# A message pass and an attention pass over a graph: node update moved into the message loop, node numbers for the comparison in PSUM, split maxima in one matmul

## What was changed

The update works on two windows (256 nodes) at a time, inside rows 100 to 156 of the message loop, with its own small buffers that take the place of the opening's edge pieces. The inverse roots of both layer norms are a chain of small operations on VectorE in place of one operation on GpSimd, and the other GpSimd work of the update goes to VectorE. `psT`, `psH` and `psA` have one PSUM bank each instead of two. The node numbers that the one-hot comparison reads stand in a PSUM bank in both passes. In the attention pass the three bf16 pieces of the maxima are columns of one matmul and a reduction on VectorE adds them; the sums' start values are loaded from `Htab`, and ScalarE waits for that load.

```diff
+FETCH, MEAN, HIDE, NORM, SECOND, TURN, HEADS, KEEP = 100, 101, 102, 103, 104, 105, 106, 107
...
-            message_pass(nc, t, k, Btab, lambda *a: sb(*a, ctx=ctx), sem, ctx)
-        with ExitStack() as ctx:
-            update_phase(nc, t, k, hTkeep, x1keep, Htab, flagrows, lambda *a: sb(*a, ctx=ctx), sem, ctx)
+            message_pass(nc, t, k, Btab, Htab, hTkeep, x1keep, flagrows, lambda *a: sb(*a, ctx=ctx), sem, ctx)
...
+def lay_iota(dve, psI, k):
+
+    words = lambda a: a.rearrange("p n c -> p (n c)").bitcast(F32)
+    return dve.tensor_copy(words(psI[:, :, :]), words(k["iota_nc"][:, :, :]))
...
+    for row in range(NG):
+        body(row, valid, updates)
+    with eng.Fori(NG, FETCH) as row:
+        body(row, always, never)
+    for row in range(FETCH, KEEP + 2):
+        body(row, valid, updates)
+    with eng.Fori(KEEP + 2, NS // 2) as row:
+        body(row, always, always)
+    for row in range(NS // 2, rows):
+        body(row, valid, updates)
...
-    psT = [ctx.enter_context(nc.psum_tensor(f"p_psT{u}", [P, C, P], BF16)) for u in range(2)]
-    psZ = [ctx.enter_context(nc.psum_tensor(f"p_psZ{u}", [P, C, H], F32)) for u in range(2)]
-    psA = [ctx.enter_context(nc.psum_tensor(f"p_psA{u}", [P, 512], F32)) for u in range(2)]
-    psH = [ctx.enter_context(nc.psum_tensor(f"p_psH{u}", [P, 512], F32)) for u in range(2)]
+    bank = lambda name, shape, dt=F32: ctx.enter_context(nc.psum_tensor(f"p_ps{name}", shape, dt))
+    psT, psH, psI = bank("T", [P, C, P], BF16), bank("H", [P, 512]), bank("I", [P, P, C], BF16)
+    psZ = [bank(f"Z{u}", [P, C, H]) for u in range(2)]
+    psAA, psX, psY = bank("A", [P, 512]), bank("X", [P, 512]), bank("Y", [P, 512])
+    psA = [psAA[:, u * (H + 1):(u + 1) * (H + 1)] for u in range(2)]
+    psW = psAA[:, 136:136 + 2 * HO].rearrange("p (w f) -> p w f", w=2)
...
+            def update_mean(q):
+                here = k["agg"][:, bass.ds(2 * q, 2), :]
+                if due(2 * q):
+                    dve.wait_ge(s_mean, 2 * q)
+                dve.wait_ge(s_agg, 2 * q + 197)
+                dve.tensor_scalar(cnt[:, 0, :], here[:, :, H], 1.0, None, ALU.max).then_inc(s_mean, 1)
+                dve.wait_ge(s_mean, 2 * q + 1)
+                dve.reciprocal(cnt[:, 1, :], cnt[:, 0, :]).then_inc(s_mean, 1)
+                dve.wait_ge(s_mean, 2 * q + 2)
+                if due(q):
+                    dve.wait_ge(s_uT, q)
+                dve.tensor_tensor(an[:, :, :], here, bc(cnt[:, 1, :], 2, H + 1), ALU.mult).then_inc(s_an, 1)
...
+                dve.wait_ge(s_V, q + 1)
+                dve.wait_ge(s_h, q + 1)
+                dve.tensor_tensor(x1_slot(q), psY[:, 0:2 * D].rearrange("p (w f) -> p w f", f=D), hq[:, :, :],
+                                  ALU.add).then_inc(s_o, 1)
+                dve.tensor_tensor(xb[:, :, :], xq[:, bass.ds(q % RQ, 1)].rearrange("p o w f -> p (o w) f"),
+                                  bc(k["lnb"][:, :], 1, 2), ALU.add).then_inc(s_xb, 1)
+                dve.wait_ge(s_o, q + 1)
+                dve.sem_inc(s_turn, 1)
+                stats(0, q, s_bn1, s_mv1)
...
+                dve.tensor_scalar(ve[:, :, :], mv[:, :, :, 1], LN_EPS, None, ALU.add).then_inc(s_root, 1)
+                dve.wait_ge(s_root, link())
+                dve.tensor_scalar(bits[:, :, :], ve[:, :, :].bitcast(I32), 1, None,
+                                  ALU.arith_shift_right).then_inc(s_root, 1)
+                dve.wait_ge(s_root, link())
+                dve.tensor_copy(half[:, :, :], bits[:, :, :]).then_inc(s_root, 1)
+                dve.wait_ge(s_root, link())
+                dve.tensor_scalar(half[:, :, :], half[:, :, :], -1.0, float(MAGIC), ALU.mult, ALU.add).then_inc(s_root, 1)
+                dve.wait_ge(s_root, link())
+                dve.tensor_copy(root[:, :, :].bitcast(I32), half[:, :, :]).then_inc(s_root, 1)
+                for _ in range(3):
+                    dve.wait_ge(s_root, link())
+                    dve.scalar_tensor_tensor(square[:, :, :], root[:, :, :], -0.5, root[:, :, :], ALU.mult,
+                                             ALU.mult).then_inc(s_root, 1)
+                    dve.wait_ge(s_root, link())
+                    dve.tensor_tensor(square[:, :, :], square[:, :, :], ve[:, :, :], ALU.mult).then_inc(s_root, 1)
+                    dve.wait_ge(s_root, link())
+                    m = dve.scalar_tensor_tensor(root[:, :, :], square[:, :, :], 1.5, root[:, :, :], ALU.add, ALU.mult)
+                    m.then_inc(s_root, 1)
+                dve.wait_ge(s_root, link())
+                assert link.n == LINKS
...
+            def update_norm(q):
+                for w in range(2):
+                    m = dve.scalar_tensor_tensor(x1_slot(q)[:, w, :], x1_slot(q)[:, w, :], mv[:, 0, w, 0:1],
+                                                 k["lng"][:, :], ALU.subtract, ALU.mult)
+                m.then_inc(s_n, 1)
+                dve.wait_ge(s_n, q + 1)
+                dve.wait_ge(s_xb, q + 1)
+                for w in range(2):
+                    m = dve.scalar_tensor_tensor(x1_slot(q)[:, w, :], x1_slot(q)[:, w, :], root[:, 0, w:w + 1],
+                                                 xb[:, w, :], ALU.mult, ALU.add)
+                m.then_inc(s_x1, 1)
+                dve.wait_ge(s_x1, q + 1)
+                dve.sem_inc(s_turn, 1)
+                stats(1, q, s_bn2, s_mv2)
+                moments(1, q, s_bn2, s_mv2)
...
-                        dve.tensor_tensor(onehot(row, u), k["iota_nc"][:, :, :], bc(rel[u][:, :], 1, P),
+                        dve.tensor_tensor(onehot(row, u), psI[:, :, :], bc(rel[u][:, :], 1, P),
                                           ALU.is_equal).then_inc(s_S, 1)
-            run_rows(dve, body, NG)
+                if up(row - MEAN):
+                    update_mean(row - MEAN)
+                if up(row - NORM):
+                    update_out(row - NORM)
+                if up(row - NORM) or up(row - SECOND):
+                    inverse_roots(row, row - NORM if up(row - NORM) else None, row - SECOND if up(row - SECOND) else None)
+                if up(row - SECOND):
+                    update_shift(row - SECOND)
+                if up(row - NORM):
+                    update_norm(row - NORM)
+            run_rows(dve, body, SECOND + NQ)
...
+            def heads(q):
+                act.wait_ge(s_HW, q + 1)
+                if due(16 * (q - 1)):
+                    act.wait_ge(s_sH, 16 * (q - 1))
+                mine = H2[:, bass.ds(q % 2, 1)].rearrange("p o w f -> p (o w) f")
+                act.copy(mine[:, :, 0:HR].rearrange("p w (h c) -> p w h c", c=HC + 1)[:, :, :, 0:HC],
+                         psW[:, :, 0:D].rearrange("p w (h c) -> p w h c", c=HC))
+                act.copy(mine[:, :, HR:HROW], psW[:, :, D:D + NH])
+                act.copy(k["attn"][:, bass.ds(2 * q, 2), :], psW[:, :, D:HO]).then_inc(s_hd, 1)
...
+            def mean_T(q):
+                pe.wait_ge(s_an, q + 1)
+                if due(q):
+                    pe.wait_ge(s_s2, q)
+                for w in range(2):
+                    m = pe.transpose(psX[0:H + 1, w * P:(w + 1) * P], an[:, w, :], k["ident"][:, :])
+                m.then_inc(s_uT, 1)
+
+            def hidden(q):
+                pe.wait_ge(s_t, 16 * (q + 1))
+                pe.wait_ge(s_aT, q + 1)
+                pe.matmul(psX[0:H, 2 * P:4 * P], k["uw1a"][:, :], hTq[:, bass.ds(q % RQ, 1)].rearrange("p o e -> p (o e)"),
+                          start=True, stop=False)
+                pe.matmul(psX[0:H, 2 * P:4 * P], k["m2"][:, :], aT[:, :], start=False, stop=True).then_inc(s_U, 1)
+
+            def second(q):
+                pe.wait_ge(s_s2, q + 1)
+                if due(min(q - 2, NQ) if isinstance(q, int) else q - 2):
+                    pe.wait_ge(s_h2T, q - 2)
+                if due(q):
+                    pe.wait_ge(s_o, q)
+                for w in range(2):
+                    m = pe.matmul(psY[:, w * D:(w + 1) * D], s2[:, w * P:(w + 1) * P], k["uw2"][:, :], start=True, stop=True)
+                m.then_inc(s_V, 1)
+
+            def turn(q):
+                pe.wait_ge(s_h2, q + 1)
+                done = min(q + 3, NQ) if isinstance(q, int) else q + 3
+                pe.wait_ge(s_o, done)
+                for w in range(2):
+                    m = pe.transpose(psY[:, 2 * D + w * P:2 * D + (w + 1) * P], h2[:, w, :], k["ident"][:, :])
+                m.then_inc(s_T2, 1)
+
+            def heads(q, summed):
+                pe.wait_ge(s_h2T, q + 1)
+                pe.wait_ge(s_agg, summed)
+                if due(q):
+                    pe.wait_ge(s_hd, q)
+                for w in range(2):
+                    m = pe.matmul(psW[:, w, :], h2T[:, w, :], k["wcat"][:, :], start=True, stop=True)
+                m.then_inc(s_HW, 1)
...
+                if (ok(2 * row - 5) or ok(2 * row - 4)) and due(summed):
+                    pe.wait_ge(s_agg, summed)
```

(106 more changed lines are left out.)

569 lines of the change are left out of this document (223 added, 346 removed).

## The computation

```python
h = relu(layernorm(x))
hn = mlp2(h, node_W1, ...)                         # 64 features for each node
msg = mlp2(concat(hn[dst], hn[src], mlp2(edge_attr)), msg_W1, ...)
agg = segment_sum(msg, dst) / maximum(segment_sum(1, dst), 1)
upd = h + mlp2(concat(h, agg), upd_W1, ...)
x1 = x + layernorm(upd) * ln_g + ln_b
h2 = relu(layernorm(x1))
hh = (h2 @ W).reshape(N, 4, 32); a_src, a_dst = einsum(hh, att_src), einsum(hh, att_dst)
# self loops are appended to src and dst
e = leaky_relu(a_src[src] + a_dst[dst]); m = segment_max(e, dst)
p = exp(e - m[dst]); alpha = p / (segment_sum(p, dst)[dst] + 1e-16)
out = x1 + segment_sum(hh[src] * alpha, dst) + bias
```

## The kernel as it stood

| | |
|---|---|
| time, median of 3 (lowest, highest) | 4397.31 us (4394.35, 4406.25) |
| profiled execution: its time, its span | 4409.01 us, 4407.2 us |
| busy in the span: PE, DVE, ACT, POOL | 87%, 55%, 61%, 72% |
| granted TensorE clock, mean | 0.816 |
| all gathers of the message pass | between 110 and 2100 us |
| all gathers of the attention pass | between 2355 and 4370 us |

### Its profile

The page is one execution under the profiler, slowest core; times in us unless marked ns, Lnnn a source line. Parts: engine busy times, 40 slices in busy tenths (PEclk is TensorE's granted clock), DMA queues, the critical chain, the costliest instruction groups (busy, mean ns, idle before and its releaser), DMA issues. The chain is left out here.

```text
span 4407.2 us, 130927 instructions
## 1 busy us (share of the span) xinstructions
PE 3836.7 (87%) x40200; PEld 3470.6 (79%) x40201; DVE 2411.3 (55%) x9997; ACT 2700.6 (61%) x4960; POOL 3186.4 (72%) x3220
## 2 busy tenths in 40 slices
PE   6788888888888888888775999999999999999999
PEld 4677777777777777777454898988888989999999
DVE  5742222222222222222574777777777777888888
ACT  5565555655655655565464666666666666666666
POOL 2777777777777777777456777777777777777774
PEclk9898999899899989999676667677777676777777
DMA  5322222222222222221242222222222222333332
GB/s 153 87 52 53 53 53 53 53 53 51 52 53 53 52 53 53 53 53 38 83 119 70 56 55 55 55 56 54 55 55 55 55 56 59 71 75 75 75 73 55
DMA packets 289846, 272.94 MB, mean 62 GB/s; under 512 B 133871, under 2 KB 210949, under 8 KB 289797
## 3 DMA queue, kind: packets, MB, share of 16 engines
q0 software_dynamic: 100352, 160.76, 18.1%
q1 hardware_dynamic: 155856, 96.09, 7.8%
q10 hardware_dynamic: 33588, 15.54, 1.2%
HBM read 242.74 MB, written 29.40 MB: 62 GB/s over the span
## 5 line engine op out<-in xcount | busy, mean ns | idle before, releaser
L519 POOL DMA_INDIRECT a_G<-Htab,a_idx x1568 | 1523.0, 971 | 494.7 <-issue 473.6
L519 POOL DMA_INDIRECT p_rows<-Btab,p_idx x1568 | 1510.5, 963 | 478.8 <-issue 477.5
L1625 PE MATMUL a_psA<-a_GP,a_S 128*128 128x132 f32 x4704 | 959.9, 385 | 1.4 <-DVE a_GP L1507 1.4
L1625 PEld LDWEIGHTS a_psA<-a_GP,a_S 128*128 128x128 f32 x4704 | 884.7, 286 | 7.7 <-DVE a_GP L1507 1.7
L819 DVE TENSOR_TENSOR p_z<-p_psZ,p_rows 128x512 f32<-128x512 f32 x294 | 198.3, 690 | 1170.9 <-SPq L631 1139.6
L1563 ACT CAST a_S<-a_Sb 128x512 f32<-128x512 bf16 x588 | 637.6, 1124 | 66.3 <-PE a_psA L1625 63.9
L959 PE MATMUL p_psA<-p_msg,p_S 128*128 128x65 f32 x4704 | 607.3, 292 | 20.4 <-ACT p_S L897 20.3
L892 ACT ACTIVATE p_msg<-p_z 128x512 f32<-128x512 f32 x294 | 181.9, 631 | 706.0 <-DVE p_z L819 685.3
L959 PEld LDWEIGHTS p_psA<-p_msg,p_S 128*128 128x128 f32 x4704 | 589.9, 207 | 23.5 <-issue 23.4
L941 PEld LDWEIGHTS p_psZ<-wc,p_s 128*128 128x128 f32 x2352 | 340.8, 211 | 326.6 <-issue 323.4
L1529 ACT COPY a_ST<-a_psT 128x1024 bf16<-128x1024 bf16 x294 | 297.6, 1012 | 435.6 <-PE a_psT L1656 398.1
(11 more groups left out here) (220 smaller groups left out, 5215.1 us busy)
## 6 DMA issues: line engine op xcount, KB each, us to landing
arena<-in_ea SPq DMA_DIRECT2D x196, 256.0 KB
p_rows<-Btab,p_idx POOLq DMA_INDIRECT x1568
a_G<-Htab,a_idx POOLq DMA_INDIRECT x1568
Htab<-arena SPq DMA_DIRECT2D x14, 476.0 KB, 3.3
n_x<-in_x SPq DMA_DIRECT2D x14, 448.0 KB, 4.0
hTkeep<-n_hT SPq DMA_DIRECT2D x14, 448.0 KB, 3.0
u_hT<-hTkeep SPq DMA_DIRECT2D x14, 448.0 KB, 4.4
u_x<-in_x SPq DMA_DIRECT2D x14, 448.0 KB, 4.2
```

The costliest lines, as they stand in the source:

```text
L519: pool.indirect_dma_start(out=rows[:, u * C + c, :], out_offset=None, in_=table, in_offset=bass.IndirectOffsetOnAxis(ap=idx[u][:, c:c + 1] ...
L1625: m = pe.matmul(psA[v][:, 0:HR], S32[v][:, c, :], GP[v][:, c, :], start=c == 0, stop=c == C - 1)
```

## Measured

The edit saved 3.7% of the run time.

| | before | changed |
|---|---|---|
| time, median (lowest, highest) | 4395.83 us (4390.54, 4406.25), 4 runs | 4234.07 us (4232.35, 4239.28), 4 runs |
| ratio, 95% interval | | 0.9631 (0.9611 to 0.9651) |
| span of the profiled execution | 4407.2 us | 4230.6 us |

The time fell by 162 us, 3.7%. Here is what answers to the earlier trace rows: the windows of all gathers of each pass, first for the tile p_rows, then for a_G (window, length, DVE busy, POOL busy, clock, DMA share, GB/s).

A forecast was written before the change was run, and what follows sets the result against it. GpSimd's gather issue was taken to bound both passes, with an idle hole between them. From 4397 us: 185 off for the hole, 120 added for rows, 50 off for collisions, 10 off at the end, about 4270 us, range 4165 to 4385.

The forecast's parts named there:

- gathers set the pace, at a floor of 1.25 us each: Both passes: GpSimd issuing 1568 gathers, one every 1.25 us, bounds each pass at 1960 us or more.
- The hole: Update phase between the passes: over 255 us without a gather, filled by the change down to 75 us, removing about 185 us.
- A row becomes about 16 us instead of 13.5, so 49 rows give back about 120 us: Message rows 100 to 148: the update's added load on TensorE and VectorE lengthens each row, costing about 120 us.
- the drain: End of message pass: about eight update rows after the last gathers, vector chain, last stores, first index load; estimated 75 us.
- The collisions between the comparison and the gathers: Both passes: VectorE's one-hot comparison stretches gathers beside it; node numbers in PSUM shrink this, counted as 50 us gained.
- I count 10 us at the end: Attention pass: one matmul for three pieces saves TensorE over 1 us a step, mostly hidden by gathers; 10 us gained.
- VectorE as coming near the gathers' pace: Attention pass: VectorE, busy 1502 of 1907 us, gets two reductions and may near the gathers' pace; no separate size given.
- The rival: Merged message rows take 19 us at a falling TensorE clock, VectorE's half-rate comparison limits attention: 4450 us; slower given 0.09.

## Afterwards

### Why the prediction was right in its sum and wrong in most of its terms

The main cause of the measured outcome is the moved update. GpSimd's gathers set the pace of both passes, and no gather ran while the update phase had the chip to itself. With the update inside the message rows, the stretch between the last gather of one pass and the first of the next fell from 265.4 to 66.8 us. A kernel with this move alone reached 0.9614 of the time before, as much as the 0.9631 of the full change. What the node numbers in PSUM gained in the message pass, the attention pass lost to the two reductions on VectorE.

The forecast was 4270 us, 127 us off 4397; measured were 4234 us, 162 us off 4396. Point by point:

- That gathers set the pace, at a floor of 1.25 us each, held in the message pass: the changed one ran at 1961.6 us against the forecast floor of 1960. In the changed attention pass (2027.9 us) they no longer did.
- The hole, the stretch without gathers between the passes, was forecast to shrink by 185 us, to 75. It shrank by 199, to 67. Right.
- "A row becomes about 16 us instead of 13.5, so 49 rows give back about 120 us" failed. A row is two steps of the message loop; one with the update in it took 13.8 us. The forecast's own parts come to 14.4 us for TensorE (11.4 and 3) and 11.2 for VectorE (7.5 and 3.7), so 1.6 of the 16 us had nothing behind it. TensorE's clock was granted at 0.99, against 0.91 in the same rows of the kernel before, with TensorE busy 382 of 400 us instead of 339. The steps then fell only some 25 us behind (the last addition of gathered rows started 29 us after the last gather instead of 4). That lag fits into seven blocks of gather buffers, and it is already part of the 67 us: adding row times on top of the drain counted it twice. The move did cost the message pass something, but another way: with the move alone, the comparison reading from SBUF as before, its gathers slowed from 963 to 984 ns and the pass became 32 us longer. In the full change the node numbers in PSUM take that away.
- The collisions between the comparison and the gathers were counted as 50 us gained by the node numbers in PSUM. The gather's mean fell to 947 ns in both passes, but only the message pass became shorter by it, by 25.5 us; in attention the gathers were no longer the limit. The 50 us would have come with gathers as the limit in both passes: with three matmuls for the maxima, node numbers in PSUM brought the moved kernel from 4236 down to 4187 us, 49 us, but from gathers that the move had slowed. The Trainium skill lists GpSimd's SBUF interfaces as shared with VectorE, with contention from instructions that have two SBUF inputs, in the "GPSIMD Engine Reference" (1. Specifications); by that, the trace agrees: a gather of 0.94 us took 1.18 beside the comparison with two SBUF inputs, and 0.95 beside the one whose node numbers come from PSUM.
- "I count 10 us at the end" for the single matmul in attention had the wrong sign. The attention pass with its tail became 50.5 us longer. The prediction named VectorE as coming near the gathers' pace and gave it no price. The two reductions (320 and 148 ns a step) stand in a ring of VectorE and ScalarE operations and the load of step values, which takes 6.84 us a step on average, where the gathers allow 6.67. Without the reductions, and with the single matmul kept, the time fell from 0.9653 to 0.9419 of the kernel before, about 103 us, and the gathers set the pace again. With the three matmuls put back instead it fell to 0.950, 68 us, and TensorE set the pace. So the single matmul's relief of TensorE is worth some 36 us, and its reductions, with the order of work that they bring, cost 103.
- The rival, slower rows at a falling clock and a comparison at half rate, did not come: the clock rose in the rows with the update, and the comparison stayed at 687 ns.

The sum came out near by luck, because the missed terms have opposite signs: 120 us too many taken for the message rows and 14 too few for the hole, against 25 too many counted for the collisions and 60 too few in attention, where 10 less were forecast and 50.5 more measured.

Three questions stay open. With masks and-ed into the values that waits use and nothing else, the changed kernel has 78.4 us between the passes instead of 66.8; that the mask in TensorE's order causes this was not tried. The two kernels with the comparison from SBUF have a mean message gather of 984 and 985 ns, where the kernel before has 963; the new order of VectorE's work in the message rows is in both, but which operation of it meets the gathers more often was not isolated. And in attention the 0.47 us of the two reductions was not parted from the wait that their place in VectorE's order adds.

### What to carry to other kernels

Where one engine issues at a floor in two phases and stands idle in the phase between them, that idle stretch is worth most of its length (199 of 265 us here), as long as the work put under the floor fits into the slack of the other engines plus the depth of the buffers. Busy shares don't show the next limit: VectorE was busy 79% of the attention pass before the change (1502 of 1907 us), yet 0.47 us more in its order cost 0.35 us a step (103 us in 294), because its operations, ScalarE's cast and the register loads form one ring that with the addition is longer than the gathers' pace (6.84 against 6.67 us). Before moving work from the engine that looks busiest to one that looks idle, add up that ring. And check that an edit moved what it was meant to move: ScalarE's earlier start left the first comparison where it was, 28 us behind the first gather, so an unchanged time there said nothing of the late start.

### What the runs showed of the hardware

- In the message rows, more work on TensorE went with quicker single pieces: in the changed kernel the granted clock was 0.92 ahead of the update's rows (busy 819 of 900 us) and 0.99 in them (382 of 400), and the mean matmul of the message sums went from 288 to 274 ns; in the kernel before it was 291 ns at 0.91. It is no rule of the busy share: in the attention pass of the kernel before, TensorE was busy 381 of 400 us at 0.72.
- A comparison of 1024 bf16 elements took the same 0.69 us with an input in PSUM, and let the gathers beside it run at 0.95 us. Over the two passes that one operand's place was worth 49 us with three matmuls for the maxima, and 46 us with one matmul and reductions.
- An indirect gather of 128 rows on GpSimd took 0.94 us and 0.30 us of issue, one in 1.25 us, in both passes.
- The load of step values into VectorE's registers (DVEq) took 1.06 or 2.29 us, once in two steps, and stood in the chain of the changed kernel with 13.4% of the stretch 3000 to 3100 us.
